# Layer 1 of a two-layer block kernel: one bias tile and one causal tile in every step, instead of stretches of 64 of each

## The chip, the cores and the metric

The kernel runs on one core of a Trainium2 chip. The metric is the device time of one execution in microseconds, the median of several runs. The engines are named as in the profile: PE (TensorE matmul), PEld (TensorE weight load), DVE (VectorE), ACT (ScalarE), POOL (GpSimd) and SP (SyncE, which here only issues DMAs).

## What is computed

The input is `x` of 8 batches, 512 tokens, 128 channels. Layer 0 (a landmark attention and a mixture of eight experts with fixed capacity) is not touched. Layer 1, cut to what matters:

```python
h = layernorm(x) * (1 + ca) + sa
x = x + ga * gated(softmax(q @ k.T / sqrt(8) + tisa_bias) @ v)      # 16 heads, full 512 x 512 scores
h = layernorm(x) * (1 + cb) + sb
h = h + mla(rmsnorm(h, g1))                                        # 16 heads, causal softmax
h = h + moe(rmsnorm(h, g2))                                        # 8 experts, the top 2 of each token
x = x + gb * h
```

The batches don't meet in layer 1: batch b's second attention needs only batch b's first.

## The kernel before

All engines' programs are written out by hand, in one loop over steps `m` (each engine has its own copy of the loop), with semaphores between them. Layer 0 and its experts take the start of the span; layer 1's loop is the rest.

**Tiles.** A tile is the scores of 128 queries of one head. A batch has 64 tiles of the first attention (bias tiles, kind 0, 512 keys each) and 64 of the second (causal tiles, kind 1, of 128, 256, 384 or 512 keys). `ORDER` (L1275) runs slots of 64 tiles, by turns a bias slot of one batch and a causal slot of the batch before: (0,0), (0,1), (1,0), (0,2), (1,1), ... (0,7), (1,6), (1,7). A step takes one tile, so there are 16 x 64 = 1024 steps and a tail.

**A bias tile.** PE multiplies the scores into one of three PSUM banks, `n % 3` (L2256); a new score matmul waits until DVE has read the tile three before. DVE adds the bias from `strips`, writes to one of five buffers `XY`, and keeps the row's extreme (L2592). POOL turns this into scores less the maximum (L1984). Three steps after the tile (`T_LAG`) PE transposes it in four pieces into a rotating bank (L2275), ACT takes the exponential out of PSUM (L2075), and once in four tiles PE multiplies four tiles with the values (L2314).

**A causal tile.** The score matmul goes to the same three banks, and DVE keeps only the maximum (L2592, form `ps<-ps,mask`). For every 16 tiles POOL splits the maxima into three bfloat16 parts (L1995 to L1998), PE turns them, ACT stores them by a DMA as three more rows of the stacked operand `stack`. From `B_LAG` = 26 steps after the tile PE computes the scores again, transposed and with the maximum subtracted (L2285, with the mask L2287), ACT takes the exponential (L2083), and PE multiplies with the values (L2324).

**Rotating banks.** What PE turns or projects ("turns": transposes, projections of `pre` and `mid`, outputs "O") goes to banks 3 and 4, and to bank 7 while the router and the expert blocks don't use it (`side_idle`, L1443). `turn_places` (L1510) plans the banks; a turn waits until ACT has emptied the one before it in its bank. Attention outputs add up in bank 5, in some slots 6 (`o_bank`, L1548). Latent output, logits, counts and expert blocks write to banks 6 and 7 by their own matmuls, and DVE reads most of these there.

**Other work between the tiles, by step of a slot.** `pre(b)` (layer norm and projections of the next first attention) runs in causal slots; `mid(b)` (gate, residual, norms and projections of the second attention) in bias slots; the router of a batch from 102 steps after its causal slot began, over 61 steps. Tokens of batches 0 to 5 are scattered by expert to DRAM (POOL, L2009), worked on in pairs of 128-row blocks (PE L2433, L2443, L2454), and gathered again (L2023). There are two block groups of three batches, with 16 pairs each: 8 pairs each in slots (1,3) and (1,4), 16 from slot (1,6), every 4 steps. Batches 6 and 7 go densely through all experts (`DENSE`), batch 6 from step 998, batch 7 in the tail.

**SP's queue** issues in this order of steps: loads for expert blocks (four per pair, after two register loads each), `store_parts` (q and k in three bfloat16 parts), `stack_up` (six DMAs per group of four heads, L1840), `next_strips` (one load of four heads' bias strips per bias slot; 12 of 16 heads lie in `strips`), the modulation rows (L1797). Before the loop it loads four stacks and then the row for `pre(1)`:

```python
                for g in range(G):
                    stack_up(0, g)
                pre_row(1)
```

PE's step before is, in this order: the turns of the step, one score matmul two tiles ahead, the values, router and expert blocks.

Of the kernel before, what the change touches and what calls it, by code (L numbers as in the profile page):

```python
# [31 lines left out]
STRIP_HEADS = 12  # L32
# [40 lines left out]
def adaln_kernel(nc, L0_attn_x, L0_attn_W_attn, L0_attn_W_proj, L0_ffn_router_w, L0_ffn_w1, L0_ffn_w2,  # L73
# [12 lines left out]
    parts1_dram = nc.dram_tensor("parts1_dram", (2, 3, C, T), BF16, kind="Internal").ap()  # L86
# [1071 lines left out]
def expert_programs(nc, sb_, sem, ps, ident, strips, bias_dram, slots_in, slots_out, experts_stored, strips_loaded, w1, w2):  # L1158
# [92 lines left out]
    def vector(dve):  # L1251
# [24 lines left out]
PLACE = {p: s for s, p in enumerate(ORDER)}  # L1276
SLOTS = len(ORDER)
ALL = SLOTS * TILES
PRE_OF = {0 if b == 1 else PLACE[1, b - 2]: b for b in range(1, B)}
MID_OF = {PLACE[0, b + 1] if b < B - 1 else PLACE[1, b - 1]: b for b in range(B)}  # L1280
MOE_OF = {PLACE[1, b + 1] if b < B - 1 else SLOTS: b for b in range(B)}

HEAD_GROUPS = ((0, 1, 2, 3), (3, 1, 2, 0))
T_LAG, B_LAG, MX_AT = 3, 26, 4
V_AT, W_AT = 10, 32
OUT_AT, O_AT, DIVIDE_AT, TURN_AT = (23, 46), (26, 49), (28, 51), (78, 101)
GROUPS = ((0, 1, 2), (3, 4, 5))
DENSE = (B - 2, B - 1)
ROUTED = B - len(DENSE)
MOE_START = {b: TILES * PLACE[1, b] + TURN_AT[1] + 1 for b in range(B)}  # L1290
HALVES = 2

STAGES = dict(wo=1, add=3, square=4, var=5, power=6, scale=8, turn=10, logits=12, read=14, top0=17, top1=20, both=21, count=22,
              gap=22, place=27, scatter=28, plan=33, fold=60)
ROUTER_STEPS = STAGES["fold"] + 1
DENSE_STAGES = dict(wo=1, add=3, square=4, power=5, scale=7, turn=10, logits=12, read=14, top0=15, top1=16, gap=18,
                    combine=20, first=12, each=6, second=2, tanh=1, mul=2, ye=9, half=2, sum=2)
LAST_STAGES = dict(wo=0, add=1, square=2, power=3, scale=4, turn=5, logits=7, read=8, top0=10, top1=10, gap=11,
                   combine=12, first=8, each=2, second=0, tanh=1, mul=1, ye=3, half=0, sum=2)
# [8 lines left out]
PAIR_STAGES = dict(load=-9, turn=0, evac=1, hidden=3, tanh=4, mul=5, out=6, copy=7)  # L1308
X_BUFS = W_BUFS = 4
# [3 lines left out]
LOADS = {n: max(at + PAIR_STAGES["load"], BLOCK_PAIRS[n - W_BUFS][1] + PAIR_STAGES["out"] + 1 if n >= W_BUFS else 0)  # L1313
         for n, (g, at) in enumerate(BLOCK_PAIRS)}
CLEAR_AT = (40, TILES + 20, 2 * TILES + 40, 3 * TILES + 50, 5 * TILES + 50)
TABLE_AT = TILES + 40
COMBINE_STAGES = dict(row=0, gather=0, add=12, done=13)
COMBINE = {0: TILES * PLACE[1, 5] + 18, 1: TILES * PLACE[1, 5] + 34, 2: TILES * PLACE[1, 5] + 50,
           3: TILES * PLACE[1, B - 1] + 34, 4: TILES * PLACE[1, B - 1] + 50, 5: ALL + 2}
# [27 lines left out]
XY_BUFS, QUADS, E_BUFS, VW = 5, 2, 3, HD + 2  # L1347
GATHER_AT, PRE_AT = 40, 2
SIDE, SIDE2, O_BANK = 6, 7, 5
LOADED_BEFORE = 48  # L1350


def kind(s):

    return ORDER[s][0]


def earlier(s):

    return sum(kind(r) == kind(s) for r in range(s))  # L1360


def head_group(s, g):

    a, b = ORDER[s]
    return HEAD_GROUPS[b % 2][g] if a == 0 else g


def tile_of(n):

    s, i = divmod(n, TILES)
    g, r = divmod(i, GROUP)
    q, j = divmod(r, 4)
    return s, g, q, j


def bias_tile(n):

    return TILES * earlier(n // TILES) + n % TILES


def tile_before(n, back):
# [41 lines left out]
def pairs_before(m):  # L1424

    return sum(at < m for _, at in BLOCK_PAIRS)


def side2_turns():

    turns_before_out, outs_before_turn = {}, {}
    for m in range(STEPS):
        for n in pairs_at(m, "out"):
            turns_before_out[n] = len(outs_before_turn)
        for n in pairs_at(m, "turn"):
            outs_before_turn[n] = len(turns_before_out)
    return turns_before_out, outs_before_turn


TURNS_BEFORE_OUT, OUTS_BEFORE_TURN = side2_turns()  # L1440


def side_idle(m):  # L1443

    return not any(first + STAGES["logits"] <= m <= first + STAGES["place"] + 1 for b, first in MOE_START.items() if b < ROUTED) and not any(
        at <= m <= at + PAIR_STAGES["copy"] + 1 for _, at in BLOCK_PAIRS) and m < MOE_START[DENSE[0]]
# [119 lines left out]
def layer1_phase(nc, sb_, sem, ps, x_sb, ident, half, mod_col, mods_dram, bias_dram, parts_dram, gate_keep,  # L1566
# [4 lines left out]
    with local:  # L1571
# [212 lines left out]
        with nc.Block() as block:  # L1784
# [752 lines left out]
            def _(dve):  # L2537
# [440 lines left out]
                for i in range(32):  # L2978
                    pre(0, i)
# [62 lines left out]
```

## Time and profile before

| | us |
|---|---|
| median of 3 runs (1950.6 to 1954.56) | 1952.2 |
| the profiled execution's own time | 1953.26 |
| span of its trace | 1951.5 |
| layer 0 and its experts, up to the first tile of layer 1 | 684.9 |
| layer 1, first tile to the end | 1266.6 |

The trace has one core, so that all rows are of that core. A row of a stretch gives its length and, for each engine, busy time with the number of instructions, then the mean clock that TensorE was granted (1.00 is 2.4 GHz, 0.50 would be 1.2 GHz throughout), the DMA engines' mean share and GB/s. Matmuls are pipelined: the time from the start of one to the start of the next is shorter than the duration shown.

### The profile page before, as it was taken

Reading aid. Unit: us, or ns where it says so; the run is one execution under the profiler, and the core shown is the slowest. Engines: PE = TensorE matmul, PEld = TensorE weight load, DVE = VectorE, ACT = ScalarE, POOL = GpSimd, SP = SyncE. Lnnn points to the kernel's source line nnn. Section 1 sums busy time; section 2 is a strip of 40 time slices with the busy share of each in tenths; the row PEclk is TensorE's granted clock in tenths of the full one; section 3 lists DMA queues with packets and bytes.
Section 4 is the critical chain, followed back from the end, with each engine's and each line's share of the span. In section 5 each row is a group of like instructions: output and inputs, shape, how many; then the busy total and the mean of one; then the engine's idle time right before and its main releaser. Section 6 shows DMA issues by size and latency. Waiting matters only on the chain. (4 is left out here: it accounts for less than half of the span.)

```text
span 1951.5 us, 50562 instructions
## 1 busy us (share of the span) xinstructions
PE 1687.4 (86%) x19203; PEld 1173.5 (60%) x19203; DVE 1365.3 (70%) x4296; ACT 991.7 (51%) x2066; POOL 730.1 (37%) x974
## 2 busy tenths in 40 slices
PE   4898889899939479989989999899999969979887
PEld 2677767777726357646736646566666635656455
DVE  6677877787721267877877787867867867875656
ACT  2554555555513146647636556467557536645442
POOL 3111221111133157625635635526616655610310
PEclk7999999999969779979969989899899879989898
DMA  4622122211017134432232311351441222246121
GB/s 118 181 78 63 37 62 80 78 50 33 8 49 251 55 128 128 136 114 71 73 97 77 114 61 64 101 159 64 129 130 64 82 85 73 76 143 186 52 59 48
DMA packets 136542, 178.52 MB, mean 91 GB/s; under 512 B 21536, under 2 KB 107744, under 8 KB 135024
## 3 DMA queue, kind: packets, MB, share of 16 engines
q1 hardware_dynamic: 111360, 149.34, 24.9%
q0 software_dynamic: 6080, 15.86, 2.6%
q10 hardware_dynamic: 18864, 10.10, 1.8%
q8 instruction: 156, 2.56, 0.6%
q14 instruction: 82, 0.67, 0.1%
HBM read 126.92 MB, written 50.17 MB: 91 GB/s over the span
## 5 line engine op out<-in xcount | busy, mean ns | idle before, releaser
L1984 POOL TENSOR_SCALAR l_XY<-l_XY,l_nmax 128x512 f32<-128x512 f32 x512 | 391.1, 771 | 233.5 <-DVE l_nmax L2592 224.2
L2256 PE MATMUL ps<-l_stack 72*128 72x512 bf16 (+3 forms) x1024 | 367.7, 367 | 88.5 <-DVE l_nmax L2592 74.8
L2592 DVE CUSTOM_DVE_ANT_0 l_XY<-ps,strips 128x512 f32<-128x512 f32 x512 | 341.2, 686 | 128.9 <-PE ps L2256 124.9
L2075 ACT ACTIVATE PT<-ps 128x512 f32<-128x512 f32 x512 | 305.1, 599 | 195.8 <-PE ps L2275 183.6
L2275 PE MATMUL ps<-ident,l_XY 128*128 128x128 f32 x2048 | 318.2, 278 | 1.7 <-POOL l_XY L1984 0.9
L2592 DVE CUSTOM_DVE_ANT_0 ps<-ps,mask 128x384 f32<-128x384 f32 (+3 forms) x512 | 244.1, 510 | 84.0 <-PE ps L2256 82.7
L2275 PEld LDWEIGHTS ps<-ident,l_XY 128*128 128x128 f32 x2048 | 240.8, 142 | 82.3 <-issue 23.3
L2256 PEld LDWEIGHTS ps<-l_stack 72*128 72x128 bf16 x1024 | 104.5, 103 | 185.7 <-DVE l_nmax L2592 111.2
L2285 PE MATMUL ps<-l_stack 75*128 75x256 bf16 (+3 forms) x512 | 164.4, 322 | 15.1 <-DMA l_stack<-max_rows 5.9
L2083 ACT ACTIVATE PT_even<-ps 128x512 f32<-128x512 f32 (+1 forms) x256 | 120.0, 493 | 43.4 <-PE ps L2287 34.2
L2314 PE MATMUL ps<-PT,v_aug 128*10 128x128 f32 x4096 | 137.1, 275 | 0.0
L2083 ACT ACTIVATE PT_odd<-ps 128x384 f32<-128x384 f32 (+1 forms) x256 | 92.5, 387 | 79.8 <-PE ps L2287 69.7
L1995 POOL CAST max_parts<-l_nmax 128x16 bf16<-128x16 f32 x32 | 8.3, 260 | 309.6 <-DVE l_nmax L2592 309.6
L2314 PEld LDWEIGHTS ps<-PT,v_aug 128*10 128x10 f32 x4096 | 99.7, 92 | 35.3 <-ACT PT L2075 16.6
L2287 PE MATMUL ps<-mask_turned,ident_b 128*128 128x128 bf16 x512 | 118.0, 231 | 0.0
L2592 DVE DVE_READ_ACCUMULATOR2_ANT l_nmax<- 128x1 f32 x1024 | 112.9, 110 | 0.0
L531 POOL DMA_INDIRECT slots_in<-h,slot_all x32 | 32.4, 1012 | 207.7 <-DVE slot_all L1106 200.4
L2285 PEld LDWEIGHTS ps<-l_stack 75*128 75x128 bf16 x512 | 52.3, 102 | 78.6 <-issue 28.1
L684 PE MATMUL ps<-X,AV 64*64 64x64 f32 x2560 | 91.6, 221 | 8.3 <-DVE X L1125 7.6
L684 PE MATMUL ps<-AV,Q 64*64 64x128 f32 (+1 forms) x1280 | 76.1, 271 | 23.5 <-DVE Q L1125 23.5
L684 PEld LDWEIGHTS ps<-X,AV 64*64 64x64 f32 x2560 | 81.3, 135 | 21.0 <-DVE X L1125 9.4
L684 PEld LDWEIGHTS ps<-AV,Q 64*64 64x64 f32 x1280 | 66.9, 138 | 30.3 <-DVE Q L1125 27.0
(382 smaller groups left out, 3191.1 us busy)
## 6 DMA issues: line engine op xcount, KB each, us to landing
l_stack<-parts_dram SPq DMA_DIRECT2D x384, 96.0 KB
stack<-parts_dram SPq DMA_DIRECT2D x48, 384.0 KB
strips<-bias_dram SPq DMA_DIRECT2D x8, 1792.0 KB, 7.0
parts_dram<-l_parts SPq DMA_DIRECT2D x32, 384.0 KB, 2.5
rows_dram<-mask SPq DMA_DIRECT2D x6, 2048.0 KB, 9.4
w_b<-table_dram SPq DMA_DIRECT2D x48, 256.0 KB, 3.0
parts_dram<-parts SPq DMA_DIRECT2D x16, 384.0 KB, 6.2
strips<-bias_dram POOLq DMA_DIRECT2D x12, 448.0 KB, 9.1
```

The lines of the kernel that those rows point to most:

```text
L531: nc.gpsimd.indirect_dma_start(slots_in, bass.IndirectOffsetOnAxis(ap=slot_all[:, b * TT + t:b * TT + t + 1], axis=0), h2[:, t, :], None, ...
L684: last = nc.tensor.matmul(out(h), lhs(h), rhs(h), start=True, stop=True)
L1984: nc.gpsimd.tensor_scalar(XY[:, c % XY_BUFS], XY[:, c % XY_BUFS], -1.0, nmax[:, c % 8:c % 8 + 1], ALU.mult, ALU.add).then_inc(y_pool, 1)
L1995: order.link(nc.gpsimd.tensor_copy(max_parts[:, c % 2, 0], nmax1[:, c % 2]))
L2075: nc.scalar.activation(PT[:, quad(u), j], src.rearrange("p (k q) -> p k q", q=P), ACT.Exp).then_inc(moved, 1)
L2083: nc.scalar.activation(turned_keys(q)[:, j], src[:, 0:T - q * P], ACT.Exp).then_inc(moved, 1)
L2256: nc.tensor.matmul(ps[:, n % 3, 0:w], stack[0:STACK, 0, h, q * P:(q + 1) * P], stack[0:STACK, 1, h, 0:w], start=True, stop=True).then_inc( ...
L2275: last = nc.tensor.transpose(ps[:, to, k * P:(k + 1) * P], XY[:, c % XY_BUFS, k * P:(k + 1) * P], ident[:])
L2285: nc.tensor.matmul(ps[:, to, 0:T - k * P], stack[:, 1, h, k * P:(k + 1) * P], stack[:, 0, h, k * P:T], start=True, stop=False)
L2287: nc.tensor.matmul(ps[:, to, 0:P], ident_b[:], mask_turned[:], start=False, stop=True).then_inc(turned, 1)
L2314: last = nc.tensor.matmul(o[32 * j:32 * j + VW], v[:, k, 4 * head_group(s, g) + j, :], PT[:, quad(u), j, k, :], start=(k == 0), stop=(k == ...
L2592: nc.vector.tensor_tensor_reduce(out=dst, in0=src, in1=add, scale=-1.0, scalar=3.0e38, op0=ALU.add, op1=ALU.min, accum_out=low).then_inc(s ...
```

## The change

The steps are laid out anew. Step m takes bias tile m (for m below 512) and causal tile m - 128 (from m = 128), so that batch b's first attention runs beside the second attention of batch b - 2: 128 steps of bias tiles alone, 384 of both, 128 of causal tiles alone, then the tail. Around it:

- Scores of both kinds share the three banks, bias first. PE's step is: transpose of a bias tile, score, transposed scores of a causal tile, score, hidden product of a block pair, the other turns, the values.
- `pre(b)` sits at steps 8 to 38 of the 64 steps of batch b - 1, `mid(b)` at steps 15 to 49 of those of batch b + 1; the router runs over 38 steps.
- All turns use banks 3 and 4 by turns; the latent output ("wo"), logits ("lg"), counts ("ct"), block inputs ("bx") and outputs ("by") are turns too, copied out of PSUM by ACT, and DVE reads the copies from SBUF. Bank 6 takes all outputs of the second attention up to batch 5, bank 7 the hidden product of block pairs.
- The stacked operands lie in five buffers of four heads each: two for bias groups, three for causal groups, all five for the last five causal groups. `stack_up` is issued 15 steps ahead of a bias group, 10 ahead of a causal one (14 for the last five). Before the loop two stacks are loaded, not four.
- `strips` holds 8 heads instead of 12; two groups are loaded per batch, not one. `XY` has four buffers instead of five.
- Three block groups of two batches with 12 pairs each (36 pairs, not 32), at pitches of 5, 4 and 3 steps; the loads of a pair are split in rows, up and down weights (three times two DMAs), two buffers each, none of them in `XY` or `PT` any more. Batch 6's dense experts begin 11 steps ahead of the last tile; before, 14.
- Scatters and gathers go out every 4, 2 or 1 steps. `T_LAG` stays 3, `B_LAG` is 22 (26 for the last two batches).

The core of the diff:

```diff
-STRIP_HEADS = 12
+STRIP_HEADS = 8
...
-ORDER = [(0, 0)] + [p for b in range(1, B) for p in ((0, b), (1, b - 1))] + [(1, B - 1)]
+CAUSAL_B = B - 2
+LATE = 2 * TILES
+BIAS = B * TILES
+ALL = BIAS + LATE
+ORDERED = [(a, m - a * LATE) for m in range(ALL) for a in range(2) if 0 <= m - a * LATE < BIAS]
+PRE_OF = {b - 1: b for b in range(1, B)}
+MID_OF = {b + 1: b for b in range(B)}
...
-T_LAG, B_LAG, MX_AT = 3, 26, 4
-V_AT, W_AT = 10, 32
-GROUPS = ((0, 1, 2), (3, 4, 5))
+T_LAG, B_LAG, MX_AT = 3, 22, 2
+V_AT, W_AT = 8, 28
+GROUPS = ((0, 1), (2, 3), (4, 5))
...
-PAIR_WINDOWS = ((0, TILES * PLACE[1, 3] + 21, 8, 4), (0, TILES * PLACE[1, 4] + 18, 8, 4), (1, TILES * PLACE[1, B - 2] + 21, 16, 4))
+PAIR_WINDOWS = ((0, MOE_START[1] + 54, 12, 5), (1, MOE_START[3] + 54, 12, 4), (2, MOE_START[5] + 45, 12, 3))
...
-XY_BUFS, QUADS, E_BUFS, VW = 5, 2, 3, HD + 2
+XY_BUFS, QUADS, E_BUFS, VW = 4, 2, 3, HD + 2
+GATHER_AT, PRE_AT, MID_AT = 40, 8, 15
+STACK_BUFS = 5
...
+def stack_buffer(a, k):
+    if a == 0:
+        return k % 2
+    return 2 + k % 3 if k < 27 else (k - 27) % STACK_BUFS
...
+    steps = [(-1, 0, 0), (-1, 0, 1)] + [(GROUP * k - 15, 0, k) for k in range(2, 4 * B)]
+    steps += [(LATE + GROUP * k - 10 - (4 if k >= 27 else 0), 1, k) for k in range(4 * B)]
...
+def turn_bank(what):
+    return 3 + SLOT[what] % 2
...
                 def bank(what):
-                    if FREED[what] is not None:
-                        pe.wait_ge(moved, FREED[what] + 1)
...
+                    if SLOT[what] >= 2:
+                        pe.wait_ge(moved, SLOT[what] - 1)
+                    return turn_bank(what)
...
-                for g in range(G):
-                    stack_up(0, g)
+                for k in range(2):
+                    stack_up(0, k)
                 pre_row(1)
...
                 for m in range(STEPS):
-                    for what in turned_at(m):
-                        turn(*what)
-                    if m + 2 < ALL:
-                        scores(m + 2)
...
+                    ahead = list(range(tiles_until(m - 1) + 2, min(tiles_until(m) + 2, 2 * BIAS)))
+                    first = [what for what in TURNS_AT[m] if what[0] == "T"]
+                    for n in range(max(len(ahead), len(first))):
+                        if n < len(first):
+                            turn(*first[n])
+                        if n < len(ahead):
+                            scores(ahead[n])
+                    for n in pairs_at(m, "hidden"):
+                        block_hidden(n)
+                    for what in TURNS_AT[m]:
+                        if what[0] != "T":
+                            turn(*what)
                     for a, u in values_at(m):
...
-                    if m < ALL:
-                        shift(m)
+                    for what in tiles_at(m):
+                        shift(*what)
```

## Rows read from the trace of the kernel before

**Rows 1.** The page: busy time, share of the span and instructions of each engine.

```profile
PE 1687.4 (86%) x19203; PEld 1173.5 (60%) x19203; DVE 1365.3 (70%) x4296; ACT 991.7 (51%) x2066; POOL 730.1 (37%) x974
```

**Rows 2.** By stretch: layer 0, slots 0-1, 2-13, 14-15, tail. Columns as above.

```profile
0.00:684.90 684.90, 548.26 (x8211) 429.97 (x8212) 436.77 (x1201) 295.33 (x582) 152.30 (x183) 0.91 0.27 82
...
684.90:834.80 149.90, 134.47 (x1642) 101.73 (x1644) 112.20 (x334) 88.94 (x151) 100.36 (x134) 0.94 0.40 131
834.80:1698.50 863.70, 791.27 (x7914) 507.05 (x7902) 658.83 (x2225) 498.82 (x1081) 433.23 (x589) 0.91 0.29 90
1698.50:1863.00 164.50, 140.90 (x1022) 86.89 (x1012) 107.74 (x404) 80.41 (x192) 34.37 (x57) 0.89 0.41 121
1863.00:1951.50 88.50, 72.50 (x437) 47.85 (x437) 49.76 (x140) 28.21 (x61) 9.86 (x13) 0.93 0.20 56
```

**Rows 3.** The same for bias slot (0,3), causal slots (1,2) and (1,3).

```profile
1028.60:1110.60 82.00, 80.83 (x952) 56.94 (x949) 64.61 (x198) 56.81 (x120) 52.45 (x70) 1.00 0.23 74
1110.60:1161.30 50.70, 44.16 (x324) 21.81 (x317) 41.01 (x168) 22.70 (x53) 17.99 (x27) 0.80 0.35 110
...
1244.00:1313.50 69.50, 59.41 (x468) 37.84 (x461) 50.67 (x196) 32.91 (x77) 17.92 (x27) 0.88 0.47 137
```

**Rows 4.** Waits: two of bias slot (0,3), then two of slots 2 to 13.

```profile
DVE l_XY L2592 <- PE ps L2256: 14.9, 20, 2.2
...
PEld ps L2256 <- DVE l_nmax L2592: 1.2, 1, 1.2
...
DVE l_XY L2592 <- PE ps L2256: 90.9, 120, 2.6
...
PE ps L2256 <- DVE l_nmax L2592: 48.6, 54, 6.7
```

**Rows 5.** Eight steps each: slot (0,3) first, last; slot (1,2) last.

```profile
1028.60:1036.30 7.70, 7.70 (x63) 4.53 (x61) 6.08 (x21) 5.80 (x15) 5.59 (x12) 1.00 0.14 46
1102.90:1110.60 7.70, 7.54 (x112) 5.68 (x110) 7.49 (x27) 5.30 (x10) 4.50 (x7) 1.00 0.44 136
1156.20:1161.30 5.10, 4.67 (x41) 2.11 (x41) 4.71 (x17) 3.30 (x9) 0.00 (x0) 1.00 0.23 63
```

**Rows 6.** PE's timeline in slot (0,3), both kinds of tile: start, duration, instruction.

```profile
1060.62 0.38 PE L2256 MATMUL ps<-l_stack 72*128 72x512 bf16 x1
1060.84 0.60 PE L2275 MATMUL ps<-ident,l_XY 128*128 128x128 f32 x4
1061.36 0.23 PE L2285 MATMUL ps<-l_stack 75*128 75x128 bf16 x1
1061.43 0.22 PE L2287 MATMUL ps<-mask_turned,ident_b 128*128 128x128 bf16 x1
1061.49 0.38 PE L2256 MATMUL ps<-l_stack 72*128 72x512 bf16 x1
1061.80 0.62 PE L2324 MATMUL ps<-PT_even,v_aug 128*10 128x256 f32 x8
1062.35 0.66 PE L2275 MATMUL ps<-ident,l_XY 128*128 128x128 f32 x4
```

**Rows 7.** DVE's line L2592 alone: slots (0,3) and (1,2), busy time.

```profile
1028.60:1110.60 82.00, 43.09 (x131) 1.00 0.23 74
1110.60:1161.30 50.70, 31.90 (x129) 0.80 0.35 110
```

**Rows 8.** Timeline at layer 1's start: SP's queue, then DVE.

```profile
677.17 16.78 SPq L1840 DMA_DIRECT2D l_stack<-parts_dram  x24
694.00 0.44 SPq L1797 DMA_DIRECT2D gb_now<-mods_dram  x1
...
697.45 1.14 DVE L2662 SCALAR_TENSOR_TENSOR y<-y,gate_keep,gb_now 128x128 f32<-128x128 f32 x4 [10.65 <-DMA gb_now<-mods_dram]
```

**Rows 9.** DMA issues: KB each and median us from issue to landing.

```profile
strips<-bias_dram SPq DMA_DIRECT2D x8, 1792.0 KB, 7.0
...
gb_now<-mods_dram SPq DMA_DIRECT2D x16, 64.0 KB, 3.2
```

More of the change, by code:

```diff
@@ L1288 @@
+PART_NO = {p: n for n, p in enumerate(PARTS)}
+HEAD_GROUPS = ((0, 1, 2, 3), (3, 2, 1, 0))
+T_LAG, B_LAG, MX_AT = 3, 22, 2
+V_AT, W_AT = 8, 28
+OUT_AT = (22, 42)
+GROUPS = ((0, 1), (2, 3), (4, 5))
 DENSE = (B - 2, B - 1)
 ROUTED = B - len(DENSE)
[L1290 removed]
 HALVES = 2
[L1293 to L1294 removed]
@@ L1295, with more @@
-ROUTER_STEPS = STAGES["fold"] + 1
[L1296 to L1299, printed above, removed]
+def more(a, b):
+    return 4 if a == 1 and b >= CAUSAL_B else 0
@@ new lines, in begin, with turned_step, values_step, out_step @@
+def begin(a, c):
+    return c + a * LATE
+def turned_step(a, c):
+    return begin(a, c) + (T_LAG, B_LAG)[a] + more(a, c // TILES)
+def values_step(a, u):
+    return begin(a, 4 * u) + (V_AT, W_AT)[a] + more(a, u // 16)
+def out_step(a, k):
+    return begin(a, GROUP * k) + OUT_AT[a] + more(a, k // 4)
+def turn_step(a, b):
+    return out_step(a, 4 * b + 3) + 5
+MOE_START = {b: turn_step(1, b) + 1 for b in range(B)}
+STAGES = dict(wo=2, add=5, square=6, var=8, power=9, scale=10, turn=13, logits=16, top0=19, top1=21, both=23, gap=23, count=26,
+              place=29, scatter=30, plan=31, fold=37)
@@ L1301 @@
+ROUTER_STEPS = STAGES["fold"] + 1
+SCATTER_EVERY = {0: 4, 1: 2, 2: 4, 3: 2, 4: 4, 5: 1}
+DENSE_STAGES = dict(wo=1, add=3, square=4, power=5, scale=7, turn=10, logits=12, top0=15, top1=16, gap=18,
+                    combine=20, first=17, each=6, second=2, tanh=1, mul=2, ye=9, half=2, sum=2)
+LAST_STAGES = dict(wo=0, add=1, square=2, power=3, scale=4, turn=5, logits=7, top0=9, top1=9, gap=10,
+                   combine=11, first=8, each=2, second=0, tanh=1, mul=1, ye=3, half=0, sum=2)
 GROUP_OF = {b: g for g, batches in enumerate(GROUPS) for b in batches}
@@ L1440 @@
[L1440 to L1446, printed above, removed]
-MADE_AT = [(-1, ("xp", 0))] + [(TILES * s + 8, ("xp", b)) for s, b in PRE_OF.items()] + [
-    (TILES * s + 32, ("xm", b)) for s, b in MID_OF.items()] + [(MOE_START[b] + STAGES["scale"], ("xf", b)) for b in range(ROUTED)] + [
+def stack_buffer(a, k):
+    if a == 0:
+        return k % 2
+    return 2 + k % 3 if k < 27 else (k - 27) % STACK_BUFS
@@ new lines, in stack_loads @@
+def stack_loads():
+    steps = [(-1, 0, 0), (-1, 0, 1)] + [(GROUP * k - 15, 0, k) for k in range(2, 4 * B)]
+    steps += [(LATE + GROUP * k - 10 - (4 if k >= 27 else 0), 1, k) for k in range(4 * B)]
+    found, used, maxima = {}, {}, {}
+    for m, a, k in sorted(steps):
+        n = stack_buffer(a, k)
+        past = used.setdefault(n, [])
+        found[a, k] = m, n, len(past) + 1, past[-1] if past else None
+        past.append((a, k))
+        if a == 1:
+            maxima[k] = sum(x == 1 for x, _ in past)
+    return found, maxima
@@ new lines, in turns @@
+    for s, b in PRE_OF.items():
+        for off, name in ((8, "xp"), (19, "pq"), (21, "pk"), (23, "pv")):
+            at[TILES * s + PRE_AT + off].append((name, b))
+    for b in range(B):
+        p = STAGES if b < ROUTED else dense(b)
+        for stage, name in (("wo", "wo"), ("turn", "xf"), ("logits", "lg")) + ((("count", "ct"),) if b < ROUTED else ()):
+            at[MOE_START[b] + p[stage]].append((name, b))
+    for n, (_, first) in enumerate(BLOCK_PAIRS):
+        at[first + PAIR_STAGES["turn"]].append(("bx", n))
+        at[first + PAIR_STAGES["out"]].append(("by", n))
@@ L1526 @@
+    return at
+TURNS_AT = turns()
+SLOT = {what: n for n, what in enumerate(what for m in range(-1, STEPS) for what in TURNS_AT[m])}
 XN_TURNS = sorted((c, what) for what, c in SLOT.items() if what[0] in ("xp", "xm"))
@@ L1862, in store_table, with planned_at, load_block_rows @@
                         sp.dma_start(table_dram[:, :, F1 + f * C:F1 + (f + 1) * C], w2[:, f * P:(f + 1) * P, :]).then_inc(table_stored, 16)
-                def load_block_pair(n):
+                def planned_at(g, row, j, most):
+                    return nc.values_load(plan[0:1, g % 2, row, j:j + 1], engines=(mybir.EngineType.SP,), min_val=0, max_val=most,
+                                          skip_runtime_bounds_check_because="the plan holds it within these bounds")
+                def load_block_rows(n):
```

956 lines of the change are left out of this document (406 added, 550 removed).

## The prediction

> **What bounds the kernel now.** I read the page first, then the time by stretch, then single slots and the waits in them. The page says that PE is the busiest engine and that no engine is full [rows 1]. By stretch, layer 0 takes 684.9 us, which the change leaves alone. Layer 1 has four parts: the opening (slots 0 and 1, 149.9), the middle (slots 2 to 13, 863.7), the closing (slots 14 and 15, 164.5) and the tail (88.5) [rows 2]. The middle is where the change works: it holds six slots of each kind.
>
> Single slots show two different limits [rows 3]. The bias slot takes 82.0 us with PE busy for 80.83 of them at the full clock of 2.4 GHz, and DVE for 64.61. DVE waits there 14.9 us for score matmuls, and the score matmul waits once for DVE, 1.2 us [rows 4]: PE sets the pace. The causal slot takes 50.7 us; DVE is busy for 41.01 of them (81%), PE for 44.16 at a mean clock of 0.80, so part of it at 1.2 GHz, after stretches in which it had waited. Over the middle PE waits 48.6 us for DVE at one line and DVE waits 90.9 us for PE at another [rows 4]: the two take turns in being late. The reader should see from this that one kind of slot leaves DVE idle and the other PE, and what may be won is the idle time of both, not work.
>
> **The middle, by PE.** The last eight steps of the bias slot take 7.70 us, 0.96 a step, at full clock [rows 5]; they hold transpose, score and values of a bias tile. To this a causal tile adds three things, by starts of following instructions [rows 6]. Transposed scores with their mask: 1061.49 - 1061.36 = 0.13 at 128 columns, of which the mask is 0.06; over 128 to 512 columns the mean is 320, so 0.07 x 2.5 + 0.06 = 0.23, where a matmul of 512 columns (1060.84 - 1060.62 = 0.22) makes it 0.14 + 0.06 = 0.20. I take 0.20, from the larger matmul. Its first score: 0.22 x 320/512 = 0.14. Its values: 1062.35 - 1061.80 = 0.55 at 256 columns, 0.69 at 320, and a quarter of that for each tile, 0.17, with 0.02 for changing over. Sum 0.53, so a step of both is 1.49 us of PE, and 64 steps are 95.4.
>
> Per batch there is other PE work. In the bias slot: 82.0 less 64 x 0.96 is 20.6, of which 26 steps of the causal tile's second half (0.37 each) are 9.6, leaving 11 for the gate, the latent projections and outputs. In the causal slot I estimate 7 for the three projections of `pre` and four outputs, each about 0.5 to 1 us like the four transposes of row 1060.84 and upward. A block pair costs (59.41 - 44.16)/8 = 1.9 us of PE [rows 3]. The middle after has 24 pairs where it had 16, and one `pre` less, about 5 us with its coupling. PE's sum: 6 x (95.4 + 18) - 5 + 24 x 1.9 = 721 us.
>
> **The middle, by DVE.** All its work there now is 658.83 us [rows 2]; 8 more pair products at about 0.7, less `pre(2)` (9) and one of three gather additions (3), make 652, 90% of 721. The tiles alone are 43.09 + 31.90 = 75 us per batch [rows 7], 1.17 a step, under PE's 1.49. But the other 30.6 us of the two slots (64.61 + 41.01 - 75) fall mostly into steps 8 to 49, where `pre`, `mid` and the router meet: there DVE has 41 x 1.17 + 27 = 75 us and PE 41 x 1.49 + 14 + 5 = 80. The three score banks let DVE be about one step late; behind a late tile PE's whole queue stands, transposes and values included. Two engines so evenly loaded don't run without loss: I charge 10% of these 80 us, an estimate, 8 per batch, less a little for the batch without `pre`, 45 in all. **The middle: 721 + 45 = 766 us.** Bounds: 698, if 0.06 us of changeovers in each 0.96 are filled by the other kind's matmuls (721 - 384 x 0.06); and 652/0.81 = 805, if DVE can be no fuller than in the causal slot. I stand nearer to PE's end because DVE reaches 97% and 92% over eight steps [rows 5].
>
> Other engines in the middle. ACT: 56.81 + 22.70 = 79.5 per batch and under 3 for the new copies "wo", "lg", "ct", of 128: covered by PE's time; they bring a handover each, no PE work. POOL: 52.45 + 17.99 = 70.4 of 128, now with scatters between the shifts; a scatter delays a transpose that has three steps of lead. SP: 48 stack DMAs per batch at 16.78/24 = 0.70 us [rows 8] are 34 us, strips and pair loads an estimated 12 more, of 128. A stack has 10 to 15 steps of 2 us before its use, the strips 15 steps for a landing of 7.0 [rows 9]; `store_parts`, which waits for DVE, stands ahead of stacks by 5 steps or more. The eight added strip loads are 14 MB at a DMA share of 0.29 [rows 2]. New waits: ACT's copy "wo" waits for the scatters of the batch before, with the exponentials queued behind it, but the last scatter is issued 8 steps (16 us) ahead; PE's "bx" and hidden products wait for loads issued 5 or 6 steps ahead, with everything on PE behind them, against landings of some 3 us. All these cost nothing while steps are near 2 us; at 0.65 us a step the cover goes (below). XY with four buffers: the transpose that frees a buffer comes in PE's order ahead of the score that DVE needs anyway, so 0.
>
> **The opening.** At step 2 DVE stood 10.65 us for the row of `pre(1)`, which SP issued behind 24 stack DMAs [rows 8]. With 12 of them the row goes out near 677.2 + 8.4 = 685.6 and lands 3.2 later [rows 9], at 689; `pre(1)` now comes at step 8, past 692. The stall goes, and nothing else is late there: the next stack is needed at step 16 and is loaded. `pre(2)` moves in here, +5. 149.9 - 10.6 + 5 = **144.3**.
>
> **The closing and the tail.** Four pairs fewer, each (69.5 - 50.7)/8 = 2.35 us of a causal slot [rows 3]: -9.4. Half a dense expert moves to the tail, about -2.5, and 26 steps of a router come in, +2. The causal groups 25 and 26 have ten steps of 0.65 us for six stack DMAs of 4.2 us and their landing, inside the rounding. 164.5 - 9.9 = **154.6**. The tail gets the 2.5 and two copies in batch 7's chain (0.6 and 0.2 with handovers): 88.5 + 4 = **92.5**.
>
> **Sum.** 684.9 + 144.3 + 766 + 154.6 + 92.5 + 1.8 (outside the span) = 1844.1, against the profiled execution's 1953.3. That one is 1.1 over the median, so I predict **1843 us**.
>
> **Rivals.**
>
> *DVE is the only bound.* PE's busy time holds its pipeline's waits, which the second kind of tile fills. PEld is busy for 56.94 of 82.0 us in the bias slot, 69% [rows 3]. Then the middle is 652/0.94 = 694, between DVE's 92% and 97%, and the time 1771. Against it: in the bias slot it was DVE that waited [rows 4]. The Trainium skill's page "Perfetto Trace Analysis", section "Identifying the Most-Contended Engine", speaks for it: matmul busy time is a poor measure of headroom, and weight-load time a better one. The trace agrees on the share, not yet on the pace. Chance 0.16.
>
> *Two banks are too few.* All turns now go by twos, 128 + some 37 per batch, 2.6 a step. If each costs PE 0.09 us more, which is what a change from score to values costs (1061.80 - 1061.49 less 0.22 [rows 6]), the middle grows by 384 x 0.23 = 89 and the time is 1932. For it: the third bank is gone, and ACT's evacuation is in every round. Against: the first eight steps of the bias slot turn both kinds at 0.96 us a step [rows 5], with three banks though. Chance 0.09.
>
> *The clock falls: slower than before.* In the causal slot, where PE waits for DVE, the granted clock is 0.80 [rows 3]. If PE's short waits at each score matmul keep it there in the middle, 721 becomes 721/0.80 = 901 and the time 1978. It decides from a middle of 875, a mean clock of 0.82. Against: PE would be busy for some 94% of the middle, and at 99% it has 1.00 [rows 3]. The Trainium skill's page "TensorE: Matmul & The Clock Gate", section "A second HAM failure mode: psum-queue depth-cycling", says that cycling through PSUM banks idles PE often enough to make the clock swing; the bias slot, which cycles its banks too, does not show it. Chance 0.05.
>
> *The change doesn't overlap.* Both kinds share one order of scores. If a causal tile waits for its stack or maxima, the bias tiles behind it wait too, and the middle stays near 860 to 875: 1938 to 1952. Chance 0.03, of which 0.01 counts as the same.
>
> **Numbers.** The forecast has 0.67. Its own range is 1795 to 1890: a middle of 720 to 805 and 10 for the other parts. The range of all, 1782 to 1905, leaves out most of the first rival and the last three. About 0.2%, 4 us, can be told from no change. Faster 0.94, same 0.01, slower 0.05.
>
> **What would show it.** Right: steps 128 to 511 take 2.0 us each, at a clock above 0.95; PE waits for DVE and DVE for PE at the score lines, each some tens of us; the wait of 10.65 us on `gb_now` is gone; the closing stays near 155. Wrong: waits of the transposes for ACT's exponentials (banks), of scores for `l_stack` DMAs (stacks), or a middle under 710 or over 810.

## The result, and the profile after

The changed kernel takes **1967.4 us** (median of 10 runs, 1963.4 to 1972.4) where the kernel before took 1952.5 beside it: a ratio of **1.0081, 95% interval 1.0066 to 1.0095**. It is 0.8% slower, a small change but clear of the noise; the prediction was 1843 us, 5.6% faster. The profiled execution took 1968.1 us, with a span of 1966.3.

The page's line of busy times, answering to [rows 1]:

```profile
PE 1689.9 (86%) x19264; PEld 1174.5 (60%) x19264; DVE 1367.5 (70%) x4312; ACT 999.5 (51%) x2100; POOL 725.5 (37%) x973
```

As foretold, the work is the same. The same five stretches as [rows 2], same columns (duration, then busy time of PE, PEld, DVE, ACT and POOL with their counts, the granted clock, DMA share, GB/s):

```profile
0.00:683.10 683.10, 545.30 (x8211) 426.92 (x8212) 436.76 (x1201) 295.34 (x582) 155.11 (x182) 0.91 0.27 79
683.10:840.00 156.90, 146.46 (x1680) 103.13 (x1678) 121.09 (x361) 89.51 (x156) 108.43 (x139) 0.95 0.48 155
840.00:1690.80 850.80, 768.36 (x7820) 504.80 (x7819) 644.53 (x2186) 491.90 (x1071) 399.47 (x567) 0.98 0.34 107
1690.80:1877.10 186.30, 154.84 (x1092) 89.58 (x1093) 111.41 (x420) 91.53 (x226) 49.61 (x71) 0.85 0.36 105
1877.10:1966.30 89.20, 74.96 (x467) 50.08 (x465) 53.66 (x148) 31.21 (x68) 12.93 (x16) 0.95 0.22 61
```

| stretch | before | predicted | after | after less predicted |
|---|---|---|---|---|
| layer 0 | 684.9 | 684.9 | 683.1 | -1.8 |
| opening | 149.9 | 144.3 | 156.9 | +12.6 |
| middle | 863.7 | 766 | 850.8 | +84.8 |
| closing | 164.5 | 154.6 | 186.3 | +31.7 |
| tail | 88.5 | 92.5 | 89.2 | -3.3 |

The middle gained 12.9 us where 98 were foretold, and the opening and the closing gave back 28.8. In the middle the clock is 0.98 and DVE is busy for 644.5 of 850.8 us (76%): neither the clock nor a full DVE explains it. The waits of the middle (engine, line, what was waited for: us, times, longest):

```profile
ACT PT L2078 <- PE ps L2269: 221.9, 237, 3.9
DVE l_XY L2522 <- PE ps L2257: 169.6, 130, 5.6
PEld ps L2269 <- ACT PT L2078: 70.5, 152, 1.7
...
PE ps L2269 <- ACT PT L2078: 29.3, 73, 1.5
```

DVE and ACT wait for PE, as before ([rows 4]: DVE's wait at the scores was 90.9). What has grown is PE's wait, at the bias transpose (L2269), for ACT's exponential (L2078). In the middle of the kernel before it was short:

```profile
PEld ps L2275 <- ACT PT L2075: 13.3, 59, 0.4
```

The timeline shows how the wait comes about, with start, duration, instruction and, in brackets, the idle time before it and what ended it:

```profile
1099.73 0.66 PE L2269 MATMUL ps<-ident,l_XY 128*128 128x128 f32 x4 [0.24 <-ACT PT L2078]
...
1100.42 0.60 ACT L2078 ACTIVATE PT<-ps 128x512 f32<-128x512 f32 x1 [0.47 <-PE ps L2269]
...
1101.07 0.24 PE L2324 MATMUL ps<-ident_b,max_parts 128*48 128x128 bf16 x1 [0.29 <-ACT PT L2078]
1101.24 0.66 PE L2269 MATMUL ps<-ident,l_XY 128*128 128x128 f32 x4
...
1101.63 0.76 ACTq L2161 DMA_DIRECT2D l_stack<-max_rows  x1
...
1102.49 0.60 ACT L2078 ACTIVATE PT<-ps 128x512 f32<-128x512 f32 x1 [0.89 <-PE ps L2282]
...
1103.14 0.66 PE L2269 MATMUL ps<-ident,l_XY 128*128 128x128 f32 x4 [0.81 <-ACT PT L2078]
```

A step has a turn of each kind, and turns go to banks 3 and 4 by twos. The transpose of 1103.14 needs the bank that the transpose of 1101.24 filled; ACT could begin to empty it only after it had copied the maxima and issued their DMA (0.76), was done at 1103.09, and PE stood for 0.81 us with the next scores queued behind. This is a long case: the exponential began 1.25 us after its transpose, where that of 1099.73 had 0.69, so some 0.56 of the 0.81 come from the DMA issue, which ACT makes once for 16 causal tiles. Without one the transpose of 1099.73 waited 0.24; the mean of PE's 73 waits is 0.40. From transpose to transpose these two steps, which have no values, take 1.51 and 1.90 us.

**The opening.** The wait on `gb_now` is gone, but DVE has a new one at 813.84 (waits of DVE from 805 to 835; SP's queue from 795):

```profile
DVE l_parts L2575 <- DMA parts_dram<-l_parts: 5.9, 1, 5.9
```

```profile
796.31 0.60 SPq L1899 DMA_DIRECT2D rows_dram<-mask  x1
799.26 19.73 SPq L1817 DMA_DIRECT2D parts_dram<-l_parts  x3
```

The split of `mid(0)` (step 105) waits until the single `parts` buffer is stored. `pre(2)`'s store was issued at step 102, behind 2 MB of clearing at step 100.

**The closing.** PE waits twice for up weights, 3.7 us each, and from 1790 to 1815 SP's queue is almost solid (waits from 1773 to 1872, then SP's timeline):

```profile
DVE hid_b L2825 <- ACT hid_b L2193: 38.2, 12, 7.4
...
PE ps L2405 <- DMA up_b<-table_dram: 7.4, 2, 3.7
```

```profile
1795.48 1.15 SPq L1872 DMA_DIRECT2D x_b<-rows_dram  x2
1797.12 1.14 SPq L1882 DMA_DIRECT2D up_b<-table_dram  x2
1798.76 1.15 SPq L1890 DMA_DIRECT2D down_b<-table_dram  x2
1799.96 4.30 SPq L1831 DMA_DIRECT2D l_stack<-parts_dram  x6
1805.27 1.36 SPq L1872 DMA_DIRECT2D x_b<-rows_dram  x2
```

Each load call starts 1.64 us after the one before it, so a pair takes 4.9 us of SP and a causal group 4.3 more. A row of two transfers (x2) spans the register load between them; the issue of one transfer alone takes 0.33 us (min/median/max in ns):

```profile
L1882 SPq DMA_DIRECT2D up_b<-table_dram x72: 332/333/841, 1264.4 to 1853.1; - x72
```

So of the 1.64 us the two issues are 0.67, and the rest goes with the two register loads.

### The profile page after: what moved, and what is told of

It is laid out like the page before. It is cut to its first block, busy times and chain, and to the rows that moved or that the text cites. A ratio compares the mean times of both kernels' runs of the same rounds, so it can differ in the third digit from the quotient of the medians.

```text
span 1966.3 us, 50857 instructions
## 1 busy us (share of the span) xinstructions
PE 1689.9 (86%) x19264; PEld 1174.5 (60%) x19264; DVE 1367.5 (70%) x4312; ACT 999.5 (51%) x2100; POOL 725.5 (37%) x973
## 4 chain that ended last, share of the span: by engine, by line
PE 44%; ACT 8%; DVE 7%; issue 6%; DMA 2%; SPq 1%; POOL 1%; ACTq 1%; POOLq 0%; DVEq 0%
PE ps L2269 11%; PE ps L2303 6%; PE ps L2257 5%; ACT PT L2078 5%; PE ps L2313 3%; PE ps L2280 2%; DVE l_XY L2522 2%; PE ps L2379 2%; PE ps L2329 2%; PE ps L1229 2%; PE ps L1238 1%; PE ps L2405 1%; PE ps L2350 1%; DVE ps L2522 1%; PE ps L2431 1%
## 5 line engine op out<-in xcount | busy, mean ns | idle before, releaser
L1989 POOL TENSOR_SCALAR l_XY<-l_XY,l_nmax 128x512 f32<-128x512 f32 x512 | 377.2, 740 | 472.2 <-DVE l_nmax L2522 464.0
L2522 DVE CUSTOM_DVE_ANT_0 l_XY<-ps,strips 128x512 f32<-128x512 f32 x512 | 349.0, 686 | 238.4 <-PE ps L2257 180.2
L2078 ACT ACTIVATE PT<-ps 128x512 f32<-128x512 f32 x512 | 305.3, 598 | 300.4 <-PE ps L2269 283.0
L2257 PE MATMUL ps<-l_stack 72*128 72x512 bf16 (+3 forms) x1024 | 352.8, 350 | 48.2 <-DVE l_nmax L2522 34.9
L2269 PE MATMUL ps<-ident,l_XY 128*128 128x128 f32 x2048 | 330.9, 284 | 36.1 <-ACT PT L2078 30.4
L2269 PEld LDWEIGHTS ps<-ident,l_XY 128*128 128x128 f32 x2048 | 224.8, 142 | 173.6 <-ACT PT L2078 86.1
L2522 DVE CUSTOM_DVE_ANT_0 ps<-ps,mask 128x384 f32<-128x384 f32 (+3 forms) x512 | 250.2, 496 | 22.4 <-PE ps L2257 22.2
L2280 PE MATMUL ps<-l_stack 75*128 75x256 bf16 (+3 forms) x512 | 159.8, 313 | 12.9 <-ACT PT_odd L2081 3.5
L2081 ACT ACTIVATE PT_even<-ps 128x512 f32<-128x512 f32 (+1 forms) x256 | 124.5, 490 | 23.1 <-PE ps L2282 22.0
L2081 ACT ACTIVATE PT_odd<-ps 128x384 f32<-128x384 f32 (+1 forms) x256 | 96.6, 383 | 28.9 <-PE ps L2282 26.1
L2280 PEld LDWEIGHTS ps<-l_stack 75*128 75x128 bf16 x512 | 50.9, 99 | 77.8 <-issue 14.3
L2282 PEld LDWEIGHTS ps<-mask_turned,ident_b 128*128 128x128 bf16 x512 | 51.6, 101 | 42.0 <-issue 6.2
```

The costliest lines, as they stand in the source:

```text
L1989: nc.gpsimd.tensor_scalar(XY[:, c % XY_BUFS], XY[:, c % XY_BUFS], -1.0, nmax[:, c % 8:c % 8 + 1], ALU.mult, ALU.add).then_inc(y_pool, 1)
L2078: nc.scalar.activation(PT[:, u % QUADS, j], src.rearrange("p (k q) -> p k q", q=P), ACT.Exp).then_inc(moved, 1)
L2081: nc.scalar.activation(turned_keys(q)[:, j], src[:, 0:T - q * P], ACT.Exp).then_inc(moved, 1)
L2257: nc.tensor.matmul(ps[:, n % 3, 0:w], stack[0:STACK, 0, h, q * P:(q + 1) * P], stack[0:STACK, 1, h, 0:w], start=True, stop=True).then_inc( ...
L2269: last = nc.tensor.transpose(ps[:, to, k * P:(k + 1) * P], XY[:, c % XY_BUFS, k * P:(k + 1) * P], ident[:])
L2280: nc.tensor.matmul(ps[:, to, 0:T - k * P], stack[:, 1, h, k * P:(k + 1) * P], stack[:, 0, h, k * P:T], start=True, stop=False)
```

## Experiments

Times are medians and are compared with the kernel before that ran beside each (medians 1950.6 to 1952.7 us). Most have 4 to 12 executions; "Two banks for scores" and the added DVE instruction in the changed kernel have two each.

### A third bank for turns, in the changed kernel

```diff
+            at = min((3, 4, SIDE2) if side_idle(m) else (3, 4), key=lambda n: used.get(n, -1))
...
-    return 3 + SLOT[what] % 2
+    return T_BANK[what]
...
-                    if SLOT[what] >= 2:
-                        pe.wait_ge(moved, SLOT[what] - 1)
+                    if FREED[what] is not None:
+                        pe.wait_ge(moved, FREED[what] + 1)
...
```

> The changed kernel with one edit: outside the three stretches of block pairs and ahead of batch 6's router, turns take the least recently used of banks 3, 4 and 7 instead of alternating 3 and 4. My theory (two banks hold two turns a step, so each bias transpose waits for ACT's exponential of the turn two before): the 102 transposes' worth of waits of L2269 on ACT's PT in the middle (70.5 + 29.3 us in the changed kernel's trace) go in the steps that have the third bank, about 350 of the middle's 462; the middle falls from 850.8 by 40 to 75 us and the whole from 1967 to 1890 to 1930. Rival A (the steps are bound by the PE instructions themselves and the waits shown are only where slack is spent): under 10 us. Rival B (DVE and its hand-overs are next at once, 644 busy of 851 us): 10 to 30 us, with DVE's share over 85% in the middle.

**1922.2 us, ratio 0.986 (0.983 to 0.989)**: 45 us less, by one bank. (Outside the pairs' stretches lie 286 of the middle's 384 steps, fewer than that text says.) The middle and its waits (L2301 is the transpose, L2287 the score):

```profile
839.10:1649.20 810.10, 732.29 (x7819) 509.84 (x7817) 639.73 (x2188) 481.43 (x1071) 399.50 (x567) 0.99 0.36 112
```

```profile
PEld ps L2287 <- DVE l_nmax L2557: 58.9, 81, 2.9
...
PE ps L2287 <- DVE l_nmax L2557: 50.6, 68, 2.6
...
PEld ps L2301 <- ACT PT L2108: 18.4, 42, 1.5
```

The middle falls by 40.7 us with the same instructions; PE's weight loads wait 18.4 us for the exponentials instead of 70.5. PE's busy time falls from 768.4 to 732.3 us with them, so part of what the profile counts as PE busy was waiting. Next in line are waits of PE for DVE, at the scores.

### Two banks for turns, in the kernel before

```diff
 def side_idle(m):
...
+    return False
```

> The kernel before with one edit: turns never take bank 7, so they alternate banks 3 and 4 in its steps of one kind as well. My theory says that two banks are short only where a step has two turns: steps of one bias tile have one turn of 0.6 us of ACT and some 1.2 us a step, so the time rises by 0 to 15 us from 1952. Rival (the third bank was worth the same wait per turn in the kernel before, 0.09 us on each of its 1,024 turns of layer 1 and more): plus 60 to 95 us.

**2019.2 us, ratio 1.033 (1.031 to 1.036)**: 66.5 us more. My number was far off, and the rival's held. The place, however, is the one my theory names, and I had miscounted it. Slot (0,3) in this kernel by steps 0 to 7, 8 to 15, 16 to 23 and 24 to 63, then the last three of these in the kernel before (its steps 0 to 7 are in [rows 5], 7.70 us):

```profile
1045.10:1055.30 10.20, 8.65 (x61) 4.16 (x59) 6.28 (x21) 6.20 (x15) 6.12 (x12) 1.00 0.14 41
1055.30:1067.10 11.80, 10.52 (x114) 6.51 (x118) 5.59 (x17) 7.78 (x18) 5.54 (x9) 1.00 0.16 51
1067.10:1083.70 16.60, 14.75 (x160) 9.04 (x152) 9.37 (x23) 9.74 (x22) 7.21 (x9) 1.00 0.31 113
1083.70:1136.70 53.00, 51.44 (x640) 36.48 (x628) 43.81 (x140) 34.06 (x69) 33.64 (x43) 1.00 0.19 62
```

```profile
1036.30:1045.80 9.50, 9.50 (x111) 6.31 (x113) 5.59 (x16) 7.25 (x18) 5.60 (x9) 1.00 0.22 65
1045.80:1059.60 13.80, 13.80 (x172) 9.41 (x168) 9.12 (x22) 10.15 (x23) 7.50 (x9) 1.00 0.38 135
1059.60:1110.60 51.00, 49.83 (x628) 36.69 (x616) 43.82 (x141) 33.61 (x67) 33.76 (x43) 1.00 0.20 63
```

The first 24 steps go from 31.0 to 38.6 us, the other 40 from 51.0 to 53.0. A causal tile's transposed scores come 26 steps after its first ones (`B_LAG` of the kernel before), so that kernel has two turns a step at the start of each bias slot: there the bank was worth 7.6/24 = 0.32 us a step, in the other 40 steps 0.05. By the starts of the tiles the six bias slots that follow a causal one grow by 8.8 to 9.6 us each, 56.6 in all, and the first two, with bias tiles alone, by 2.3 and 2.0. The clock is 1.00 in all the rows shown.

With two banks for turns on both sides, the change goes from 2019.2 to 1967.4, 52 us faster. The rest of the change gains; the gain was paid for with the bank.

### One DVE instruction more per step

```diff
+                    if LATE <= m < BIAS:
+                        nc.vector.tensor_reduce(idle[:, m - LATE:m - LATE + 1], mask[:, 0:64], AX.X, ALU.max)
```

In the changed kernel:

> The changed kernel, with one more DVE instruction in each of the 384 steps of the middle: the maximum of 64 columns of the mask into a column that nobody reads, about 0.18 us by the nearest rows (reductions of 32 to 64 elements took 0.18 to 0.22 us), 69 us in all. Theory 1 (the two turn banks pace most steps and DVE has slack in them): the time rises by 15 to 40 us, well under the 69 added. Theory 2 (DVE paces the middle, with its waits for PE only their echo): by 55 to 75 us.

In the one with the third bank:

> The same added DVE instruction in the kernel with the third bank (1922 us). Theory 1 (with the bank back, DVE is next at once: by eight steps DVE or PE is full in turn): the time rises by more than in the changed kernel, by 40 to 65 us. Theory 2 (PE's own instructions are next): by no more than in the changed kernel.

The changed kernel went to **1974.0 us** (ratio 1.011, 1.009 to 1.014), the one with the third bank to **1942.5** (0.996, 0.995 to 0.998). The instruction in the first of them (count | busy us, mean ns | idle before):

```profile
L2901 DVE TENSOR_REDUCE idle<-mask 128x1 bf16<-128x64 f32 x384 | 82.8, 216 | 0.0
```

The 82.8 us are a sum of durations that overlap with DVE's other rows. In the timeline of that run the added instruction starts with the one before it, and the next starts 0.13 us later:

```profile
1102.87 0.13 DVE L2523 DVE_READ_ACCUMULATOR2_ANT l_nmax<- 128x1 f32 x1
1102.87 0.21 DVE L2901 TENSOR_REDUCE idle<-mask 128x1 bf16<-128x64 f32 x1
1103.00 0.67 DVE L2523 CUSTOM_DVE_ANT_0 l_XY<-ps,strips 128x512 f32<-128x512 f32 x1
```

By that start 384 of them cost at most 50 us. DVE's busy time in the middle gives less. The rows are of the changed kernel and of the one with the third bank, both with the added instruction:

```profile
842.10:1700.50 858.40, 770.76 (x7820) 505.78 (x7819) 677.30 (x2572) 491.84 (x1072) 389.01 (x567) 0.98 0.34 106
841.40:1668.70 827.30, 737.96 (x7819) 511.38 (x7817) 674.43 (x2571) 482.39 (x1072) 389.22 (x567) 0.98 0.35 110
```

It rose by 32.8 us (from 644.5) and by 34.7 (from 639.7). So 33 to 50 us were added, not the 69 that I had counted on. The time of the changed kernel rose by 6.5, a fifth of that at most (from two runs, 5.7 apart), that of the other by 20.3, about half. Both are below what I expected; their order is right. DVE does not pace the middle of the changed kernel; once the bank is back it paces much of it, at a busy share of 79%.

### Two banks for scores, three for turns

```diff
-                    src = ps[:, n % 3, 0:keys(a, q)]
+                    src = ps[:, n % 2, 0:keys(a, q)]
...
-    return 3 + SLOT[what] % 2
+    return 2 + SLOT[what] % 3
...
```

> The changed kernel with the five banks of scores and turns shared out the other way: two for scores and three for all turns, in every step. PE's queue still issues scores two tiles ahead, so with two score banks each score waits until DVE has done with the tile two before. Theory 1 (only the turns' ring is short; DVE, which had slack for all but 6.5 of 83 us of added work, empties two score banks in time): faster than 1967, 1900 to 1950. Theory 2 (each ring of two stops PE in turn, whatever it holds): slower than 1967, by 20 to 120 us, with PE's waits for DVE at the score matmul above 150 us in layer 1 where they were some 45.

**1987.5 us, ratio 1.020 (1.017 to 1.022)**: slower, as theory 2 has it, by the 20 us at the low end of its range. Its waits from 839 to 1710 us, some 400 steps of both kinds:

```profile
PEld ps L2257 <- DVE l_nmax L2522: 130.4, 275, 4.0
PE ps L2257 <- DVE l_nmax L2522: 81.5, 140, 3.8
```

In the changed kernel's middle the second of these waits was 20.9. By the starts of the tiles the loss lies in the opening, with bias tiles alone and one turn a step: 19.3 us more. The middle is 9 us shorter than the changed kernel's, where the third bank added to three banks of scores made it 40.7 shorter. So with both kinds a third bank for turns gained little when the scores gave it up.

### The clearing at another step

```diff
-CLEAR_AT = (40, 100, 150, 200, 260)
+CLEAR_AT = (40, 86, 150, 200, 260)
```

> The changed kernel with one number changed: the second clearing of rows_dram moves from step 100 to step 86, away from the store of parts at step 102. My theory (the 2 MB of the clearing stand ahead of that store in the DMA engines, and DVE's split at step 105 waits 5.9 us for it, PE and ACT behind DVE): steps 104 to 112 fall from 18.3 us by 6 to 9, the whole to 1958 to 1961. Rival (the store is late because its own split and SP's other loads are late): the wait stays over 4 us and the time within 3 us of 1967.

**1962.8 us, ratio 1.0054 (1.0033 to 1.0074)**, some 5 us less. The wait of 5.9 us is gone from the trace, and the opening is 151.3 us, 5.6 shorter: the cause is right; the 4.6 us are less than the 6 to 9 I expected.

### One weight load for a pair, in the last group

```diff
-                        load_block_up(n)
+                        (load_block_up if n < LONE else load_block_both)(n)
...
+                        sp.dma_start(both_w[:, n % W2_BUFS, k, :], table_dram[bass.ds(e, 1)].rearrange("a p f -> p (a f)"))...
```

> The changed kernel with one edit: the 12 block pairs of the last group (pairs 24 to 35) load up and down weights of a block with one transfer and one register load, into four buffers that lie in the strips' memory, free after the last bias tile; SP then has 4 register loads and 4 transfers a pair instead of 6 and 6. My theory (SP's queue paces the 12 pairs at 6.5 us each with its 4.9 us a pair and 4.3 us a causal group): the closing falls from 186.3 us by 15 to 30, PE's two waits of 3.7 us for up_b go, and the whole falls to 1937 to 1952. Rival A (the chain of PE, ACT and DVE within a pair paces them, by the 40.7 us that DVE's products wait for ACT): under 5 us. Rival B (the low clock of the closing, 0.85, is the cause and not the effect): the clock stays at 0.85 and the time within 8 us of 1967.

**1962.6 us, ratio 1.0046 (1.0026 to 1.0066)**: 5 us, of which the closing has 2.7. That misses theory 1 by far and lies where rival A put it. So the number of loads was not what counted. SP's timeline in this kernel:

```profile
1796.52 4.22 SPq L1844 DMA_DIRECT2D l_stack<-parts_dram  x6
1801.93 1.17 SPq L1885 DMA_DIRECT2D x_b<-rows_dram  x2
1803.57 1.22 SPq L1905 DMA_DIRECT2D strips<-table_dram  x2
1805.27 1.14 SPq L1885 DMA_DIRECT2D x_b<-rows_dram  x2
1806.90 1.13 SPq L1905 DMA_DIRECT2D strips<-table_dram  x2
1812.05 1.13 SPq L1885 DMA_DIRECT2D x_b<-rows_dram  x2
```

SP stands idle from 1808 to 1812, and yet the weights come late: by the order of the code each load stands behind the next pair's rows, which wait for PE to free one of two row buffers, and behind the six stack transfers.

### Rows and weights in five buffers, eight steps ahead

```diff
-PAIR_STAGES = dict(load_x=-6, load_up=-2, load_down=2, turn=0, hidden=3, tanh=4, mul=5, out=6)
+PAIR_STAGES = dict(load_last=-8, load_x=-6, load_up=-2, load_down=2, turn=0, hidden=3, tanh=4, mul=5, out=6)
...
+                    if n < LONE + LAST_BUFS:
+                        wait_turned(sp, ("by", LONE - 1))
+                    else:
+                        wait_turned(sp, ("by", n - LAST_BUFS))
...
```

> The changed kernel with one edit: the 12 pairs of the last group take their rows as well as their weights into a ring of five buffers in the strips' memory, four transfers a pair, all issued eight steps ahead. In the run with one weight load a pair SP was not full, but each pair's weights stood in SP's queue behind the next pair's rows, which waited for PE to turn the rows of the pair two before (two row buffers), and behind the six transfers of a causal group. Theory 1 (the loads are late by that order, and what PE waits for them, some 15 us between steps 592 and 616, goes with it): the closing falls from 183.6 us to 165 to 175, the whole from 1962.6 to 1945 to 1954. Theory 2 (the hand-overs of a pair every three steps, six on the two turn banks, set the pace whatever the loads do): within 5 us of 1962.6.

**1954.3 us, ratio 1.0015 (1.0001 to 1.0030)**: 13 us less than the changed kernel, at the upper end of theory 1's range, and against rival A of the run before. Five buffers and the earlier issue came together; which of the two it was, was not tried. The closing is 173.6 us, 12.7 shorter:

```profile
1689.70:1863.30 173.60, 148.18 (x1092) 85.70 (x1093) 111.31 (x420) 91.51 (x226) 49.30 (x71) 0.87 0.38 113
```

### The kernel before without its stall

```diff
                 for g in range(G):
                     stack_up(0, g)
-                pre_row(1)
+                    if g == 1:
+                        pre_row(1)
```

> The kernel before with one edit: SP issues the row of the first pre() between the second and the third of the four causal-free stacks ahead of layer 1's loop, not behind the fourth, so that DVE's stall of 10.65 us at step 2 goes as it does in the changed kernel. Step 2 of the prediction took the whole stall as gain: 1952 less 10.6 is 1941 to 1943. The rival (the other engines worked off their queues in that stall, since the changed kernel's first 64 steps are only 5.1 us shorter, and the work waits elsewhere now): 1946 to 1949.

**1944.5 us, ratio 0.996 (0.9945 to 0.9975)**, 6 us less, between the two. In its trace 2.5 us of the wait are left:

```profile
DVE y L2663 <- DMA gb_now<-mods_dram: 2.5, 1, 2.5
```

Slot 0 went from 76.2 to 68.1 us: 8.1 us for the 8.15 us of wait that went. Here the stall was worth what it lasted.

### All three mended

The third bank, now also between one pair's hidden products and the next pair's; the clearing at step 86; five buffers.

> The changed kernel with the third turn bank, now also in the steps between one pair's hidden product and the next (two of five in the first group of pairs, one of four in the second), the clearing at step 86, and the loads of the last group in a ring of five. If the three causes are independent, their gains add: 45 of the third bank outside the pairs, some 3 to 8 more between them, 5 of the clearing, 10 to 20 of the loads: 1890 to 1907. If the gains cover each other (an engine is next everywhere), it stays above 1910.

**1897.9 us, ratio 0.972 (0.971 to 0.974)**: 2.8% faster than the kernel before, and inside the expected range. The separate gains (45.2, 4.6 and 13.1) make 1904.5; the 6 us below that may be the banks between the pairs, which had no run of their own. It is still above 1890, the upper end of the prediction's own range. The opening, the middle and the closing:

```profile
682.90:833.10 150.20, 141.70 (x1681) 105.03 (x1680) 122.14 (x360) 89.22 (x155) 108.72 (x139) 0.97 0.51 162
833.10:1631.60 798.50, 724.04 (x7820) 509.97 (x7818) 639.05 (x2188) 480.45 (x1071) 400.94 (x567) 0.99 0.36 114
1631.60:1799.60 168.00, 141.92 (x1091) 84.35 (x1092) 111.54 (x420) 90.44 (x226) 49.74 (x71) 0.88 0.39 117
```

## Why the prediction was wrong

**The step that failed: turns as hand-overs that cost PE nothing.** "The middle, by PE" took 1.49 us a step from a bias slot in which both kinds of tile run, and said of ACT's copies that "they bring a handover each, no PE work". The 0.96 us of [rows 5] and the timeline of [rows 6] were measured with three turn banks; the change takes the third away. Taking it away from the kernel before raises the first eight steps of the bias slot, which turn both kinds, from 7.70 to 10.20 us. The rival "Two banks are too few" named the mechanism, and I held those eight steps against it, adding "with three banks though": the clause was the answer, not a reservation. Its price, 0.09 us a turn and 89 us in all, was too high for the bank alone, but far nearer than the nothing in my sum: giving the bank back, in 286 steps of the middle and then in more, returned 40.7 and 52.3 us. The middle was 84.8 over, so the bank is the larger part of the miss, and not all of it.

The Trainium skill's page "Perfetto Trace Analysis", section "Matmuls", says that independent groups should rotate through different PSUM banks, so that one is emptied while the next is filled. This case agrees and adds a number: two banks were not enough for two turns a step. Its section "Optimization Strategy" says that a gap that repeats on the engine that should be full can mean too few buffers; the 152 waits of PEld for ACT are that gap, and 42 are left with the third bank.

**Terms beside it.**
- *The lag.* The prediction counted 384 transposed causal tiles in the middle. They come 22 to 26 steps late, so the middle has 362 of them, and the closing has 123 and not 103 as before (instructions of L2280, L2285 before). At the prediction's 0.20 and 0.17 us that is 22 x 0.37 = 8.1 us out of the middle and 20 x 0.37 = 7.4 into the closing.
- *The pairs.* The prediction put 24 pairs into the middle; it has 22 (176 instructions of L2405, 8 a pair). At 1.9 us that is 3.8 less.
- *The coupling with DVE.* With the bank back, the lag and the pairs counted, the middle is 798.5 against 766 - 8.1 - 3.8 = 754, 44 us over. If all of it is coupling, the charge of 45 was half of what it should be. For that: with the third bank PE waits for DVE at the scores (58.9 us of weight loads above), and 20.3 of the 35 to 50 added us of DVE are felt. It is not shown: how the 44 us divide between the pairs' steps, where the third bank is still missing, and uneven work of DVE was not tried.
- *The opening*, 12.6 over. Of this 5.6 is the store of `parts`, three steps ahead of its next use, for which the prediction had no wait. `pre(2)`, at 5, cost some 6.5 (steps 64 to 127 take 80.2 us with the clearing moved, slot 1 took 73.7), 1.5 more. The other 5.5 lie in the first 64 steps, which take 71.1 us where 76.2 less the stall is 65.6. The third bank does not bring them back (70.7 in that run), and the stall's worth is not the reason; what it is stays open.
- *The closing*, 31.7 over. Loads: 12.7 by the experiment. "Four pairs fewer" were two: L2405 has 112 instructions in it, 8 a pair, so 14 pairs of 16, 2 x 2.35 = 4.7. The lag 7.4. The banks 5.6 (173.6 to 168.0). The sum is 30.4. The prediction covered the pairs' loads by "5 or 6 steps ahead" of landings of 3 us, but did not ask what the loads stand behind in SP's queue when pairs come every three steps.
- *Right*: layer 0; the work of all engines; the steps' clock; the stacks, whose loads hold up nothing in the middle; the tail within 3.3.

**The rivals.** "DVE is the only bound" falls, for the changed kernel, with the 33 to 50 us of DVE work that cost 6.5. "The clock falls" falls with a clock of 0.98 in the middle, though its time, 1978, came nearest of all: that is luck. The prediction set beside it the Trainium skill's page "TensorE: Matmul & The Clock Gate", section "A second HAM failure mode: psum-queue depth-cycling"; here the cycling through two banks stopped PE's weight loads 152 times, and the middle's clock is 0.98, against 0.99 with the third bank: the trace doesn't show the swing. "The change doesn't overlap" falls with the 52 us at equal banks. And the range was at fault too: each rival's price was put on the middle alone, and it left 10 us for the other parts, which came out 39.2 over.

## What to carry to other kernels

Before a duration measured in the old kernel is used for the new one, ask which buffers it had while it was measured and whether the change takes one away; for a ring (buffers used in turn) that two streams share, count what both put into it in a step, and what can stand ahead of the emptying. Look at what a load stands behind in its queue, not only at how many steps ahead it is issued. To learn whether an engine paces a stretch, give it useless work there: what the time does not rise by is slack. Measure what was added by the engine's busy time, not by the durations of the added rows.

## What the runs showed of the hardware

- A DMA issue in ACT's queue held up ACT's own work: with the 0.76 us of the maxima's DMA ahead of it, an exponential began 1.25 us after its transpose instead of 0.69, and PE stood for it, at the next transpose.
- A load call of two transfers whose addresses come from memory took 1.64 us of SP, of which the two issues are 0.33 each.
- An added DVE instruction of 0.22 us did not cost 0.22 us: 384 of them, 82.8 us of durations, raised DVE's busy time by 32.8 us, and the row behind started 0.13 us later, as rows overlap with their neighbours.
- PE's busy time holds waits: a third bank lowered it by 48 us over the whole changed kernel (1689.9 to 1641.9), and taking it away raised it by 46 in the kernel before (1687.4 to 1733.1), with the same number of instructions.
- One PSUM bank was worth more than any other single thing tried: 66.5 us in the kernel before and 45 in the changed one, with the same instructions on every engine. In the kernel before the mean clock was 0.911 with it and 0.908 without.
